# Scaling the expert result by its router weight: ScalarE against VectorE

**Trace summary.** One profiled execution on the slowest core, in us unless ns is written; L12 is line 12 of the kernel. 1 busy time (PEld: TensorE's weight loads), 2 busy tenths in 40 slices (PEclk: granted clock), 3 DMA queues, 4 the chain that ended last, 5 costly groups with the idle time before them and its releaser, 6 DMA issues.

```text
span 504.0 us, 15115 instructions
## 1 busy us (share of the span) xinstructions
PE 419.4 (83%) x4337; PEld 339.9 (67%) x4338; DVE 300.6 (60%) x1049; ACT 323.9 (64%) x672; POOL 341.8 (68%) x409
## 2 busy tenths in 40 slices
PE   4676998999999999985998999999999998993000
PEld 3554676586766776864887888888888887882000
DVE  3565666476665756612666677777676776662432
ACT  2444656365654655513999899999999998893000
POOL 7164878687877777770677577777767776685564
PEclk9996999799998999995999999999999999997555
DMA  8636232143322431243455555656565655641998
GB/s 219 183 94 196 70 106 69 59 118 96 110 65 66 152 99 49 85 160 110 145 182 193 173 188 188 192 187 201 188 197 198 200 188 164 210 158 42 322 377 300
DMA packets 63760, 79.35 MB, mean 157 GB/s; under 512 B 8317, under 2 KB 43521, under 8 KB 63722
## 3 DMA queue, kind: packets, MB, share of 16 engines
q1 hardware_dynamic: 46634, 56.84, 35.7%
q0 software_dynamic: 8640, 17.84, 10.7%
q10 hardware_dynamic: 8448, 4.20, 2.8%
HBM read 31.56 MB, written 24.02 MB: 110 GB/s over the span
## 4 chain that ended last, share of the span: by engine, by line
PE 31%; POOL 26%; issue 21%; DMA 8%; SPq 4%; ACT 3%; DVE 2%; POOLq 1%; ACTq 0%; DVEq 0%
POOL routed_parts L498 13%; PE banks L741 7%; POOL routed_rows L479 7%; PE banks L723 6%; DMA part_t<-routed_parts 4%; DMA rows<-routed_rows 3%; PE banks L777 3%; PE banks L889 2%; PE banks L761 2%; POOL meta L506 2%; PE banks L702 2%; PE banks L701 2%; POOL rstd L470 2%; SPq L342 1%; POOL part_t L513 1%
## 5 line engine op out<-in xcount | busy, mean ns | idle before, releaser
L498 POOL DMA_INDIRECT routed_parts<-y,meta x142 | 139.6, 983 | 73.4 <-issue 51.6
L479 POOL DMA_INDIRECT routed_rows<-row,slots x128 | 126.3, 987 | 37.4 <-issue 33.8
L1233 DVE SCALAR_TENSOR_TENSOR h<-h 128x512 f16<-128x512 f32 x142 | 99.2, 699 | 50.0 <-ACT h L654 47.8
L889 PE MATMUL banks<-xT,w 128*128 128x256 f16 x852 | 118.6, 277 | 3.7 <-ACT h L651 1.1
L904 PE MATMUL banks<-w_t,h 128*128 128x128 f16 x1704 | 106.9, 219 | 1.3 <-DVE h L1233 1.3
L904 PEld LDWEIGHTS banks<-w_t,h 128*128 128x128 f16 x1704 | 100.9, 98 | 3.4 <-DVE h L1233 1.5
L651 ACT ACTIVATE h<-banks 128x512 f32<-128x512 f32 x142 | 83.1, 585 | 26.1 <-PE banks L889 22.4
L654 ACT ACTIVATE h<-h 128x512 f16<-128x512 f32 x142 | 89.5, 630 | 5.0
L889 PEld LDWEIGHTS banks<-xT,w 128*128 x852 | 74.9, 99 | 19.4 <-issue 7.8
L741 PEld LDWEIGHTS banks<-w_s,h_s 128*128 128x128 f32 x512 | 64.9, 195 | 14.0 <-issue 9.7
L741 PE MATMUL banks<-w_s,h_s 128*128 128x128 f32 x512 | 69.6, 284 | 0.0
(11 more groups left out here) (116 smaller groups left out, 461.2 us busy)
## 6 DMA issues: line engine op xcount, KB each, us to landing
w_t<-w SPq DMA_DIRECT2D x71, 320.0 KB
rows<-routed_rows SPq DMA_DIRECT2D x71, 130.0 KB
part_t<-routed_parts SPq DMA_DIRECT2D x32, 256.0 KB, 4.6
adj_t<-in_adj SPq DMA_DIRECT2D x16, 256.0 KB
out<-x ACTq DMA_DIRECT2D x16, 256.0 KB, 5.2
routed_parts<-y,meta POOLq DMA_INDIRECT x142
w_in<-in_L_ffn_W1p SPq DMA_DIRECT2D x8, 256.0 KB
w_in<-in_L_ffn_W2p SPq DMA_DIRECT2D x8, 256.0 KB
```

The source lines that it names most:

```text
L479: pool.indirect_dma_start(routed, bass.IndirectOffsetOnAxis(ap=slots[:, g.slot3, r, j:j + 1], axis=0), row[:, g.slot3, j, r, :], None).the ...
L498: pool.indirect_dma_start(parts, bass.IndirectOffsetOnAxis(ap=meta32[:, t2.slot4, a, 1:2], axis=0), y[:, t2.slot, a, :], None).then_inc(s_ ...
L889: mm = pe.matmul(banks[:, 4 + u, v * TILE:(v + 1) * TILE], w16_at(at, 0, a, 2 * u + v), xT[:, t0.slot, b, 0:TILE], start=m == 0, stop=m == 2)
L1233: dve.scalar_tensor_tensor(out=h16[:, t0.slot, 1, u, :], in0=h[:, u, :], scalar=HS, in1=h16[:, t0.slot, 0, u, :], op0=ALU.mult, op1=ALU.su ...
```

**Old kernel.**

| what | before |
|---|---|
| median of 3 runs | 500.15 us (497.67 to 505.69) |
| the profiled execution | 505.74 us, span 504.0 us |
| TensorE matmul busy | 419.4 us (83%) |
| VectorE busy | 300.6 us (60%) |
| ScalarE busy | 323.9 us (64%) |
| GpSimd busy | 341.8 us (68%) |
| first use of `y` to the last | 241.8 to 460.5 us of the span |

**Reference program.**

```python
x = x + (adj @ (layernorm(x) @ gnn_weight) + gnn_bias)
n = layernorm(x)
shared = gelu(n @ W1s + b1s) @ W2s + b2s
topw, topi = top_k(softmax(n @ Wr), 2)            # 8 experts, 2 per token
mask = one_hot(topi) * topw / sum(topw), summed over the 2
h = gelu(einsum('bsd,edf->bsef', n, W1p) + b1p)   # 128 -> 512
priv = einsum('bsef,efd->bsed', h, W2p) + b2p     # 512 -> 128
x = x + shared + einsum('bsed,bse->bsd', priv, mask)
```

**Change tried.** ScalarE no longer multiplies `y_b` by the weight between its two gelu units of step s. VectorE does it, as the last thing of the step in which it made `y_b`, so for tile `t1` where ScalarE did it for `t2`. The waits are the same three, for the other tile.

```diff
@@ scalar, tile_step
                 if t0:
                     unit(0)
-                if t2:
-
-                    wait(t_y_b, t2.done)
-                    wait(s_y_out[t2.slot], t2.half * 32)
-                    wait(t_meta, t2.done)
-                    for a in range(2):
-                        last = act.activation(y[:, t2.slot, a, :], y_b[:, t2.slot, a, :], ACT.Copy,
-                                              scale=meta[:, t2.slot4, a, 0:1])
-                    last.then_inc(t_y, 1)
                 if t0:
                     unit(1)
@@ vector, tile_step
                 if t0:
                     low(1)
+                if t1:
+
+                    wait(t_y_b, t1.done)
+                    wait(s_y_out[t1.slot], t1.half * 32)
+                    wait(t_meta, t1.done)
+                    for a in range(2):
+                        last = dve.tensor_scalar(y[:, t1.slot, a, :], y_b[:, t1.slot, a, :], meta[:, t1.slot4, a, 0:1], None,
+                                                 ALU.mult)
+                    last.then_inc(t_y, 1)
```

**Outcome.** The edit saved 1.0% of the run time.

The changed kernel took 497.48 us (median of 20 runs, 494.07 to 507.28), the kernel before 502.81 us in the same comparison (20 runs). The ratio is 0.990, with a 95% interval of 0.9865 to 0.9933: faster by 1.0%, about 5 us.

A forecast was written before the change was run, and what follows sets the result against it. The prediction took TensorE and ScalarE, both nearly full, to hold each other in the expert stage, leaving TensorE to bound it after the change. Saving 0.10 us on some 64 tiles, 6 us, took 500 to 494 us, range 487 to 505.

The forecast's parts named there:

- the sum: Expert stage: 3.03 minus 2.93 is 0.10 us a tile, times some 64 undisturbed tiles, 6 us off 500.
- relief of ScalarE: Expert stage: two activations fewer, 0.68 us a tile; ScalarE falls from 2.87 to about 2.2 us and stops mattering.
- TensorE's own 2.93: Expert stage: TensorE's unheld pace, 2.93 us between one tile's up matmuls and the next's, against 3.03 a tile.
- The two paces: Expert stage: TensorE's own 2.93 us and ScalarE's 3.12 us step over the same tile, each held a little by the other.
- y ready earlier: Expert stage: y follows y_b within the same step, so somewhat earlier; scatters and their buffers should not hold it.
- GpSimd as follower: Expert stage: GpSimd only looks full; its scatter starts 0.81 us after ScalarE has finished y, so it follows.
- VectorE as the new pacer: Rival, expert stage: in-order VectorE, 94% full, makes tiles 3.2 us, costing 12 us, 512 us; slower by over 2%: chance 0.15.

**Why the time was forecast and the reason was not.**

**The time.** Forecast were 494 us with a range of 487 to 505, and a gain of 6 us; measured were 497.48 us against 502.81, a gain of 5 us (ratio 0.990, 0.9865 to 0.9933). The direction and the size held. The step that gave them did not, so the agreement is in part luck: the sum took 0.10 us from each of 64 tiles, the middle of the loop gave 0.070 us a tile, and the tiles around the loop gave a part that the sum did not treat apart.

**The step that failed: relief of ScalarE.** The prediction said that TensorE and ScalarE held each other, and that with ScalarE eased each tile would fall from 3.03 us to TensorE's own 2.93. With the change in place and two idle activations put back on ScalarE at the old place, ScalarE was busy 38.4 of 40 us, more than the 38.0 before the change, and a tile took 3.007 us, against 2.989 with the change and 3.059 before. So ScalarE's load is worth at most 0.018 of the 0.070 us gained in the loop, and even these 0.018 us stand in a wait for row loads. In the kernel before, TensorE waited for ScalarE's gelu for 0.5 us in 100. ScalarE's idle share rose because it had been full, not because it had been the pacer.

The two paces that the prediction set against each other, 2.93 us for TensorE and 3.12 for ScalarE, were single steps, and the next step of each is the other way round:

```profile
346.75 0.83 PE L889 MATMUL banks<-xT,w 128*128 128x256 f16 x6
```

```profile
345.71 0.68 ACT L664 ACTIVATE y<-y_b,meta 128x128 f32<-128x128 f32 x2
```

TensorE's up matmuls started 2.93 us and then 3.14 us apart (340.68, 343.61, 346.75), ScalarE's scalings 3.12 and then 2.93 us (339.66, 342.78, 345.71). Both engines alternate at one common pace. As a floor the 2.93 us was well read: with the change 34 of 40 tiles in the middle of the loop take 2.93 to 2.99 us, and each eighth, where the loop turns, takes 3.24 to 3.25, hardly less than the 3.24 to 3.30 before.

**The main cause of the outcome.** The largest part of the gain comes from TensorE's sequencer. Ahead of each tile's up matmuls it reads the weight offset from SBUF into a register, and in the changed kernel the matmuls start 0.63 us after that read ends in 35 of 40 tiles, and 0.54 us in the five at the loop's turn. The read took 0.358 us on average before the change and 0.309 after, 0.049 us less, and the time between the last down matmul and the first up matmul fell by the same 0.049 us of the 0.070 us a tile. Over the 56 steps of the hardware loop that is 2.7 us of the 3.9 us that the loop gained, by an estimate from its 40 middle tiles, and of the 5 us in all. A shorter wait for row loads ahead of the turning gives another 0.015 us a tile. That the read is on the path was shown by doing it twice: a tile went from 2.989 to 3.658 us, 0.67 us more for 0.64 us of additional read and register operations, and the kernel to 538.57 us. That its length goes with the tile's was seen across kernels: with no scaling on any engine the read took 0.524 us and a tile 3.191 us, slower than the change with less work; with the scaling on ScalarE one step earlier 0.553 and 3.226 us. In these two, in the change, before it and with ScalarE loaded again, the tile minus the read is 2.67 to 2.70 us.

**Why the read became shorter.** It was not made cheaper; it came at another moment. Before the change ten of 40 reads were long, 0.42 to 0.51 us, and each of the ten began 0.05 to 0.16 us after GpSimd had started a scatter; those ten alone make 0.043 of the 0.049 us. The change brings y forward: the first scatter starts 2.3 us after the bias step starts, on average, where it was 3.5 us, and no read begins within 0.8 us behind a scatter's start any more. With ScalarE loaded again the scatter starts at 3.0 us, and the reads are short as well, none within 0.35 us behind a scatter's start: what counts is where scatter and read fall against each other, and not that y is early. This goes by the traces; no run moved the scatter alone, and what it does to the read is not shown. The two variants with reads above 0.5 us on average are another case: there the copy of the down weights filled 0.94 or more of the DMA engines during the read, on average.

**y ready earlier, and GpSimd as follower.** The prediction said that y would come somewhat earlier and that scatters and buffers would not hold it. The first part held. For the second, place matters more than was thought: with the same scaling on VectorE but one step later the kernel took 513.69 us, for TensorE then waited 11.3 us in 100 for row loads that hang on GpSimd's progress. In the last tiles it helps the change: TensorE's wait for row loads after the loop was 3.7 us before and 1.1 us after, by one trace each.

**VectorE as the new pacer.** The rival said 512 us, with VectorE at 3.2 us a tile. It did not come about: VectorE is busy 33.0 of 40 us and the scaling costs 0.50 us a tile, where 0.61 was reckoned from the layernorm's like instruction. Taking the work off every engine made nothing faster (503.37 us).

**What stays open.** With ScalarE loaded again the whole kernel took 500.50 us, ratio 0.996 (0.992 to 1.000), so more of the total may be lost than the loop explains; the trace puts 2.6 us in the last 8 tiles, which was not tested. And ScalarE's relief is not worthless in every order: with the register read moved ahead of the down matmuls, the kernel with the scaling on ScalarE took 508.72 us and the one with it on VectorE 499.28 us, since there the down matmuls waited for VectorE's half of h, and that for ScalarE's. Each account of the loop rests on one trace per kernel.

**What to carry to other kernels.**

Two engines at 95% or more busy do not say which sets the pace: put the removed load back as idle work and see whether the gain goes. Where the array idles and the profile names only "issue", look at what its sequencer does there, above all reads into registers, which took 0.30 us here or up to 0.71, depending on when they came. Read an engine's pace from many steps, since one step can be the short or the long one of a pattern. In a kernel whose four engines were all busy for 28 of 40 us or more, the place of an instruction can be worth more than its cost: here the same scaling gave 0.990 or 1.026 of the time, so a moved piece of work is to be tried at more than one place.

**What the runs showed of the hardware.**

A register read of one number from SBUF by TensorE's sequencer took 0.30 us at its shortest and 0.64 us with its register operations. Two things go with longer reads. Of the 218 reads of the nine traces, between 290 and 410 us, that met nothing of the copy of the down weights between SBUF buffers, 13 began 0.04 to 0.16 us after GpSimd had started a scatter, and took 0.41 to 0.51 us; the other 205 took 0.37 us or less. And in the two kernels where every read met that copy, they took 0.39 to 0.71 us; but it is not enough by itself, as seven reads of the kernel with the read moved took 0.30 to 0.34 us under it. Both are seen together in traces, and neither was tested by itself. The Trainium skill, page "DMA: Bandwidth & Descriptors", section "Latency and other measured facts", puts the floor of such a load at about 600 ns. The traces show half of that for the load alone, 0.30 us, and come near it, with 0.64 us, only if the register operations are counted in.

In the middle of the loop GpSimd's scatter took 0.95 to 0.98 us before the change, and after it 1.30 us and more in 35 of 80 cases. These are two scatters of the change and, in the second fence, what VectorE did meanwhile:

```profile
345.83 0.95 POOL L498 DMA_INDIRECT routed_parts<-y,meta  x1 [0.30 <-issue]
...
347.14 1.30 POOL L498 DMA_INDIRECT routed_parts<-y,meta  x1 [0.17 <-issue]
```

```profile
346.90 0.69 DVE L1224 SCALAR_TENSOR_TENSOR h<-h 128x512 f16<-128x512 f32 x1 [0.29 <-ACT h L654]
```

The scatter that starts at 347.14 us falls 0.24 us into the low half of h, a VectorE instruction with both inputs in SBUF, and takes 0.35 us longer. In the change's loop the scatters that start with 0.4 to 0.6 us of a low half still to run take 1.30 to 1.47 us; those that start during the bias step, which has one input in PSUM, take 0.95 to 0.96 us. The Trainium skill, page "SBUF — State Buffer", section "Who interferes with whom", says that a VectorE instruction with two SBUF inputs contends with a GpSimd instruction that reads SBUF, and the traces agree. The same section names `tensor_scalar` in a two-port mode as one that shuts GpSimd out; 26 scatters that started during the new scaling, itself a `tensor_scalar`, took 0.95 to 0.97 us; no run here shows whether it was in such a mode. The longer scatters cost the change nothing visible: no wait of TensorE from 300 to 400 us, beyond 0.2 us for row loads, hangs on GpSimd.
